# Reordering the start of a routed feed-forward kernel: folds, loads, routing steps, scatters and the attention turn

**Profiler page.** How to read it: one execution, slowest core, us unless ns; L and a number is a source line. 1 busy time by engine, 2 the same in 40 slices (tenths; PEclk the granted TensorE clock), 3 DMA queues, 4 the chain that set the end, 5 groups by cost and what they waited for, 6 DMA issues and landing times.

```text
span 289.3 us, 8180 instructions
## 1 busy us (share of the span) xinstructions
PE 255.7 (88%) x2842; PEld 236.8 (82%) x2842; DVE 130.7 (45%) x603; ACT 131.2 (45%) x289; POOL 132.5 (46%) x165
## 2 busy tenths in 40 slices
PE   4699898999999999999999999999999999999000
PEld 4136897999989998899988999799999999999000
DVE  4668856456332279026751279124541141142420
ACT  4445663265557363654647363653653333332000
POOL 7364072655572631755146550756157520550550
PEclk9999999999999999999999999999999999999855
DMA  6995097922571228422482225422292273222220
GB/s 214 348 310 172 7 166 205 202 91 75 131 163 54 57 75 130 119 84 57 74 182 75 58 74 124 118 78 68 59 201 92 82 169 116 75 75 75 91 73 9
DMA packets 61787, 33.48 MB, mean 116 GB/s; under 512 B 33267, under 2 KB 57652, under 8 KB 61750
## 3 DMA queue, kind: packets, MB, share of 16 engines
q1 hardware_dynamic: 56454, 22.47, 32.7%
q0 software_dynamic: 4096, 8.40, 10.2%
q10 hardware_dynamic: 1200, 2.10, 2.2%
HBM read 10.54 MB, written 15.07 MB: 89 GB/s over the span
## 4 chain that ended last, share of the span: by engine, by line
PE 61%; DVE 11%; DMA 8%; issue 7%; POOL 5%; ACT 3%; SPq 1%; POOLq 0%; ACTq 0%
PE bank L1161 26%; PE bank L1140 6%; PE bank L1142 6%; PE bank L1141 6%; POOL back L528 5%; PE bank L1094 3%; DMA back<-y_rows,slot_i 3%; PE bank L1186 3%; DMA wqkv_top<-in_L_attn_Wqkv 2%; DMA b_raw<-in_L_ffn_b 2%; ACT w_raw L622 1%; PE bank L1067 1%; PE bank L1207 1%; PE bank L1201 1%; PE bank L1192 1%
## 5 line engine op out<-in xcount | busy, mean ns | idle before, releaser
L1161 PE MATMUL bank<-w_s,h_s 128*128 128x128 f32 (+1 forms) x960 | 133.2, 282 | 2.3 <-DVE y_sb L874 2.2
L1161 PEld LDWEIGHTS bank<-w_s,h_s 128*128 128x128 f32 x960 | 116.9, 192 | 4.9 <-issue 4.2
L610 ACT ACTIVATE h_s<-bank 128x512 f32<-128x512 f32 x120 | 71.2, 593 | 77.5 <-PE bank L1142 74.9
L515 POOL DMA_INDIRECT x_rows<-x_s,slot_i x64 | 63.1, 985 | 77.6 <-issue 68.4
L528 POOL DMA_INDIRECT back<-y_rows,slot_i x64 | 61.1, 954 | 68.0 <-issue 39.5
L1140 PE MATMUL bank<-xT,w_s 128*128 128x128 f16 x480 | 86.8, 219 | 0.1
L1142 PE MATMUL bank<-xT,w_s 128*128 128x128 f16 x480 | 86.8, 219 | 0.0
L1141 PE MATMUL bank<-xT,w_s 128*128 128x128 f16 x480 | 86.8, 219 | 0.0
L1140 PEld LDWEIGHTS bank<-xT,w_s 128*128 128x128 f16 (+1 forms) x480 | 47.8, 99 | 2.2 <-issue 1.2
L1141 PEld LDWEIGHTS bank<-xT,w_s 128*128 128x128 f16 (+1 forms) x480 | 46.9, 98 | 2.0 <-issue 1.3
L1142 PEld LDWEIGHTS bank<-xT,w_s 128*128 128x128 f16 (+1 forms) x480 | 46.9, 98 | 0.0
(11 more groups left out here) (126 smaller groups left out, 232.6 us busy)
## 6 DMA issues: line engine op xcount, KB each, us to landing
y_rows<-y_sb SPq DMA_DIRECT2D x56, 128.0 KB, 1.9
w_raw<-in_L_ffn_W ACTq DMA_DIRECT2D x2, 1024.0 KB, 7.4
w_s<-in_L_ffn_W SPq DMA_DIRECT2D x8, 256.0 KB, 5.1
x_rows<-nought SPq DMA_DIRECT2D x2, 960.0 KB, 8.7
res<-in_L_attn_x SPq DMA_DIRECT2D x4, 256.0 KB, 7.4
x_rows<-x_s,slot_i POOLq DMA_INDIRECT x64, 2.7
back<-y_rows,slot_i POOLq DMA_INDIRECT x64, 2.6
out<-res SPq DMA_DIRECT2D x3, 256.0 KB, 2.2
```

The source lines that it names most:

```text
L515: g.indirect_dma_start(x_rows[u % ROOMS], bass.IndirectOffsetOnAxis(ap=slot_i[:, l, c, t:t + 1], axis=0), x_s[:, t, :, :].rearrange("p h d ...
L610: s.activation(h_s[:, q % 3, :], up_ps[q % 3][:, :], ACT.Relu).then_inc(e_hi, 1)
L1161: r = mm(o[:, 0:D], h_s[:, q % 3, c * P:(c + 1) * P], w2_s[c][:, bass.ds(e, D)], start=(c == 0), stop=(u > 0 and j < E and c == CH - 1), s ...
```

**Old kernel.**

| what | value |
|---|---|
| time, median of 3 (lowest, highest) | 289.84 us (287.75, 291.32) |
| profiled execution: its own time, its span | 291.32 us, 289.3 us |
| TensorE busy | 255.7 us, 88% of the span |
| VectorE, ScalarE, GpSimd busy | 130.7, 131.2, 132.5 us |
| TensorE busy in 0 to 10 us, 10 to 20 us | 3.19 us, 9.90 us |
| TensorE busy in 254 to 269 us, 269 to 289.3 us | 13.58 us, 0.00 us |
| first layer's weights | two loads of 1024 KB, median 7.4 us from issue to landing |
| DMA bytes in 10 to 20 us | 325 GB/s |

**Computes.**

```python
x = L0_attn_x                                   # (4, 512, 128) float32
x = x + 0.5 * ffn(layernorm(x))                 # layer 0; layer 1 has the same weights
x = x + attn(layernorm(x))
x = x + 0.5 * ffn(layernorm(x))                 # layer 1

def ffn(x):                                     # 8 experts, top 2, width 512
    logits = flat_x @ W_router + b_router
    top_vals, top_idx = jax.lax.top_k(logits, 2)
    # router_weights: softmax over the two chosen logits
    for e in range(8):
        h = jax.nn.relu(flat_x @ W1[e] + b1[e])
        y = h @ W2[e] + b2[e]
        final_output = final_output + y * w[:, None]

def attn(x):
    q, k, v = jnp.split(x @ Wqkv + bqkv, 3, axis=-1)
    q, k = q / norm(q), k / norm(k)
    return (q * sum_over_tokens(k * v)) @ Wout + bout
```

**Change tried.** The folds of the second half of the experts move from ticks 8 to 12 to ticks 11 to 15, behind the first tile at tick 10, and go to other PSUM banks. Batch two (index 1) gets the wide table of routing steps, and its picking begins two ticks later. The second half of the first layer's weights is issued by ScalarE in tick 3, behind the cast of the first bias. The load of batch two's tokens moves ahead of the second bias and the blanking of the scatter buffer, behind a wait for the first half of the weights. A one-column square root is computed at the start. In layer 0 the scatters of units 1 to 3 wait, after four indirect DMAs, for those four to land. From the turn on, the steps of attention come one tick later, and the second layer's routing with them.

```diff
@@ schedule
-    ATT = dict(first=0, second=1, stats=2, var=3, norm=4, bias=6, turn=7, xT=8, kv=9, v=10, query=9, q=10, qq=11,
-               kk=12, kxv=14, inverse=15, sums=17, weight=18, project=20, out=21)
-    CLOSE = 2
-    ROUTE_LEN, PICK_LEN, ATT_LEN = 6, 5, 23
+    ATT = dict(first=0, second=1, stats=2, var=3, norm=4, bias=6, turn=8, xT=9, kv=10, v=11, query=10, q=11, qq=12,
+               kk=13, kxv=15, inverse=16, sums=18, weight=19, project=21, out=22)
+    CLOSE = 1
+    ROUTE_LEN, PICK_LEN, ATT_LEN = 6, 5, 24
-    pick = {0: 5, 1: 15, 2: 27, 3: 45}
-    fold_at = {(0, 0): 4, (0, 1): 7, (0, 2): 7, (0, 3): 7, (1, 0): 8, (1, 1): 10, (1, 2): 11, (1, 3): 12}
-    up_hi_at = {(0, 0): 6, (0, 1): 7, (0, 2): 7, (0, 3): 8, (1, 0): 9, (1, 1): 11, (1, 2): 12, (1, 3): 13}
-    up_lo_at = {(0, 0): 9, (0, 1): 9, (0, 2): 9, (0, 3): 9, (1, 0): 10, (1, 1): 12, (1, 2): 13, (1, 3): 14}
+    pick = {0: 5, 1: 17, 2: 27, 3: 45}
+    fold_at = {(0, 0): 4, (0, 1): 7, (0, 2): 7, (0, 3): 7, (1, 0): 11, (1, 1): 12, (1, 2): 13, (1, 3): 15}
+    up_hi_at = {(0, 0): 6, (0, 1): 7, (0, 2): 7, (0, 3): 8, (1, 0): 12, (1, 1): 13, (1, 2): 14, (1, 3): 16}
+    up_lo_at = {(0, 0): 9, (0, 1): 9, (0, 2): 9, (0, 3): 9, (1, 0): 13, (1, 1): 14, (1, 2): 15, (1, 3): 17}
-    sort_at = {j: begin[0] + 2 * j - (3 if j else 2) for j in range(E)}
+    sort_at = {j: begin[0] + 2 * j - 3 for j in range(E)}
...
-        fold_ps = (up_ps[0], up_ps[1], up_ps[2], down_ps[0], down_ps[1], up_ps[2], down_ps[0], down_ps[1])
+        fold_ps = (up_ps[0], up_ps[1], up_ps[2], down_ps[0], down_ps[1], down_ps[0], ps_a, ps_a)
@@ sync: issues of loads at the start
             sp.dma_start(b_r[:, :], row(b_router).to_broadcast((P, E))).then_inc(br_in, 16)
+            sp.wait_ge(w1_in[0], 16)
+            load_x(1)
             sp.wait_ge(bias_room, 2)
...
             load_blank(0)
-            load_x(1)
             load_down(0)
@@ gpsimd: scatter(u)
                 for n, (t, c) in enumerate(itertools.product(range(bs[0] * TB, (bs[-1] + 1) * TB), range(2))):
+                    if l == 0 and u and n == PACK:
+                        pool.wait_ge(s_done[u], 16 * n)
@@ scalar
             load_up(0)
-            load_up(1)
+            act.wait_ge(is_warm, 1)
+            s.activation(warm[:, :], warm[:, :], ACT.Sqrt).then_inc(is_warm, 1)
             for n in range(TICKS):
+                if n == 3:
+                    load_up(1)
...
-                if n == 10:
+                if n == 12:
                     b2_high()
@@ vector
             v.memset(b1_raw[:, :], 0.0).then_inc(bias_room, 1)
+            v.memset(warm[:, :], 1.0).then_inc(is_warm, 1)
...
-                if n == 11:
+                if n == 13:
                     b2_low()
@@ tensor: route_turn, fold_up, product_up, product_down
+                if i == 2:
+                    pe.wait_ge(w1_lo, 2 * CH)
...
-                if k >= 5:
-                    pe.wait_ge(w1_lo, k - 2)
+                if k == 5:
+                    pe.wait_ge(w1_lo, 4)
+                elif k == 6:
+                    pe.wait_ge(r_xT, 2)
+                elif k == 7:
+                    pe.wait_ge(w1_lo, 7)
...
-                if q == 2:
-                    pe.wait_ge(w1_lo, 6)
...
                 if q < 2:
-                    pe.wait_ge(w1_lo, 7 + q)
+                    pe.wait_ge(w1_lo, 6)
```

More of the change, by code:

```diff
@@ L191, in macaron @@
         b1_s = sb("b1_s", [64, HALF * P], F16)
+        warm = sb("warm", [P, 1])
         R4 = LAYERS * BATCH * TB
@@ L266, in macaron @@
         b1_lo = sem("b1_lo")
+        is_warm = sem("is_warm")
         u_pos = sem("u_pos")
```

**Forecast.** TensorE, busy 88% of the span, was taken to bound the kernel; 2.6 (start) + 0.9 (first unit) + 1.7 (attention) - 0.8 (packed scatter) = 4.4 us, 289.84 to about 285.4 us, range 282.8 to 288.6.

**Outcome.** Slower: a run takes 2.7% more time than it did.

The changed kernel takes 298.82 us (median), the kernel before 290.12 us in the same sessions. The ratio is 1.0268 with a 95% interval of 1.0217 to 1.0319: slower by about 7.8 us, where 4.4 us less had been forecast. The ratio compares the faster executions alone and the medians all of them, so the medians differ by 8.7 us. The profiled execution was one of the faster ones (294.84 us, span 293.1 us; others run to 300.72 us, at mean granted clocks down to 0.949 against 0.965 in the trace), so the trace shows the mechanism and about half of the loss.

The account below looks back on a forecast made before the run.

Parts of the forecast that it names:

- the term for the pauses: Batch two's packed scatter: two ticks of delay and a 2 to 3 us pause use up the slack; 0.8 us taken off.
- strongest way to the other side: Pauses make the second unit wait some 4 us for rows; with later delay about 291 us; slower by over 2%: 0.04.
- The start: First fold's wait for the first layer's bias: second megabyte of weights moved behind it, bias about 2.5 us sooner; 2.6 us counted.
- The first tile ahead of the later folds: Start of the kernel: only reorders TensorE's work, the tile still waiting for the fourth block's fold, cast and rest; nothing counted.
- the mask and the sorting matrix: First unit: wide steps for batch two remove waits on mask, 0.6 us, and sorting matrix, about 0.3 us; 0.9 us in sum.
- Attention: Turn's waits for ScalarE in all four batches, 1.7 us, all go one tick later, behind an up product of about 0.7 us.

**Why the prediction was wrong.**

The prediction forecast 285.4 us, 4.4 us less, and the kernel took 298.82 us against 290.12 us, by the ratio 7.8 us more. Of these some 12 us between forecast and measurement, about 6.5 us are the term for the pauses, and the rest are gains that did not come.

**The main cause is the pause between the two packs of four indirect DMAs in batch two's scatter.** With all pauses taken out of the changed kernel it took 291.52 us, ratio 1.0016 (0.9964 to 1.0067); with the pause in batch two's scatter alone 298.32 us, ratio 1.0312; with it in batches three and four alone 294.66 us, ratio 1.0134. The prediction had this term: two ticks of later picking and a pause of 2 to 3 us were to use up the slack of batch two's rows, and it took off 0.8 us, without a working. Against the kernel with no pause the pauses cost 1.0268 - 1.0016 = 2.5%, about 7.3 us. So the mechanism was seen and its price was mis-sized, in three steps:

- *The length of the pause.* It was put at 2 to 3 us. In the changed kernel the fourth scatter took 6.99 us to land, and GpSimd stood still for 6.80 us. Five loads of attention constants had been issued from 40.63 us on, and the fourth scatter went out at 42.54 us. With batch two's picking put back, and in the kernel before with the pauses alone, the fourth scatter went out ahead of these loads, and the pause was 2.96 and 2.38 us. That the loads are the reason is argued from these times; no run moved them. Nor are they the only crowd: in the kernel before with the pauses alone, batch three's pause, which fell beside the read-back of batch two's rows, was 5.52 us. The median over all 64 scatters of the changed kernel is 2.3 us. Without a pause a slow landing costs once, at the end (in the kernel before the read-back began 5.89 us behind the issue of the last scatter); with it, the second pack also begins late. The Trainium skill, "DMA: Bandwidth & Descriptors", in "Anatomy of one DMA — SWDGE (gpsimd) path", puts the fixed cost of a DMA issued from GpSimd at about 2 us: the median here agrees, and the 6.99 us does not.
- *The start of the scatter against the slack.* The prediction named the two ticks and the slack and did not subtract one from the other. The first scatter went out at 38.71 us instead of 36.08, and the read-back, with the pause on top, at 56.41 us instead of 50.90. With the 4.38 us that the read-back took to land in the changed kernel, the kernel before had its rows near 55.3 us by estimate, for a tile that began at 57.73 us: 2.4 us of slack. TensorE was free for this tile at 57.23 us in the changed kernel, 0.5 us sooner, and not 3 us sooner as the prediction assumed. So 5.5 us of delay, less 2.4 us, and 0.5 us more, make the 3.6 us that it waited.
- *What follows a wait.* Nothing was counted for the clock. After 3.61 us without a matmul the granted clock from 57 to 70 us was 0.87 instead of 1.00, by estimate another 1.7 us. The prediction's strongest way to the other side was this mechanism, a wait of some 4 us, and it put the time at 291 us with nothing for the clock.

**The start gave less than 2.6 us, and what it gave was lost at once.** Putting the second megabyte of weights behind the bias did bring the bias sooner, but by 1.35 us (4.67 us to landing instead of 6.02), and the first fold moved from 10.10 to 8.75 us; in the traces of the five runs that keep this change it began at 8.79 to 9.51 us. The first tile ahead of the later folds was counted at nothing, and that step failed too: TensorE now waits 1.4 us for the low halves of the weights before up products and 1.0 us before a fold, where it had waited for none of this before. These 2.4 us are as much as the 1.35 us and the 0.9 us of the mask and the sorting matrix together. In three of the six traces with this order of folds the granted clock between 15 and 35 us is also down, to 0.91 to 0.93, by estimate another 1.4 to 1.8 us; it was 1.00 in the kernel before. No run put the folds back, so their share is read from the traces alone. The run without pauses, which keeps all of this, shows the sum: no gain that can be measured.

**Attention gave nothing.** The 1.7 us that TensorE waited for ScalarE in the four turns are gone, as forecast, but after 100 us three waits for VectorE's copies of the down product add up to 2.5 us. The idle time of TensorE between 110 and 200 us went from 1.97 to 2.54 us. With the attention steps put back a tick, the 1.6 us for ScalarE returned, the waits for the copies behind 100 us fell to 0.7 us, and the kernel took 297.64 us, ratio 1.0259 (1.0149 to 1.0369), a difference from the later steps that the interval cannot show: the wait had been moved to another engine's queue. The prediction looked at the turn alone and not at what VectorE has to do in the tick into which the steps move.

**What stays open.** How much of the loss needs the later picking: with batch two's picking put back and the pauses kept, the trace shows a pause of 2.96 us and no wait for rows, but the time was 295.39 us with an interval of 1.0103 to 1.0348. And the trace of the changed kernel shows half of its loss; its slower executions have no trace. Traces of two variants with the same wait are slower ones and show more low clock. With the attention steps put back (297.03 us) the window behind the wait is at 0.74:

```profile
57.00:70.00 13.00, 9.60 (x80) 9.46 (x80) 3.28 (x22) 4.43 (x9) 6.55 (x8) 0.74 0.63 147
```

With the pause in batch two alone (298.07 us) it is at 0.87, and 15 to 35 us is at 0.93. That the rest of the changed kernel's loss is of this kind is argued from these traces and not shown.

**What to carry to other kernels.**

A wait between two packs of small transfers turns the landing time of the first into part of the chain, and that time must be read in the stretch where it will run: here 2.3 us is the median, and 6.99 us was taken beside a burst of loads. Before a producer is moved later, look for the transfer that it triggers and its slack at the consumer; here 2.4 us of slack stood against a read-back 5.5 us later, from two ticks and one pause of 6.80 us. A wait removed from a saturated engine counts as gain only when the engines that feed it in the next tick have room. And a wait on TensorE can cost the clock behind it as well: behind the waits of 3.4 to 3.6 us here the granted clock was 0.74 to 0.87 over 13 us.

**What the runs showed of the hardware.**

The clock fell to the lower of its two levels after short gaps too, and not each time. In the changed kernel a fold behind a wait of 1.02 us took 1.13 us at a granted clock of 1.00. With the pauses taken out the same fold behind the same wait took 1.81 us, and the down product behind it was slow as well (1.83 us instead of 1.16), at a granted clock of 0.57 between 30 and 33 us. Its timeline:

```profile
28.87 1.81 PE L1110 MATMUL bank<-w_raw,centre 128*128 128x512 f32 x2 [1.02 <-DVE w_s L766]
```

Its window:

```profile
15.00:35.00 20.00, 18.03 (x136) 10.88 (x134) 11.66 (x44) 10.68 (x23) 8.48 (x8) 0.91 0.72 208
```

The granted clock of the window is 0.91. The only other gap of TensorE in this execution between 16 us and the fold was one of 0.95 us before the first tile, and the changed kernel's trace has both gaps too, at 1.00. In the kernel before, whose folds and first tiles run without these waits, the window's clock was 1.00.

All three waits of 3.4 to 3.6 us for read-back rows were followed by a low clock, 0.74 to 0.87 between 57 and 70 us. Of the waits for VectorE's copies between 80 and 82 us, one of 2.5 us was followed by 0.91 between 80 and 100 us (the kernel before with the pauses alone), and two of 1.8 and 2.0 us by 1.00 (batch two's picking put back; the pause in batches three and four alone).
